# Splitting the experts' up weights once, in the time mix, instead of once per expert tile

### Which function is being tuned?

```python
y = jax.nn.gelu(jnp.einsum('bsd,fd->bsf', x, wgw) + wgb, approximate=False)
h = y * (jnp.einsum('bsd,fd->bsf', x, w1w) + w1b)        # d = 128, f = 512
out = jnp.einsum('bsf,df->bsd', h, w2w) + w2b
return (acc + out * g[..., None], None)                   # g: gate of this expert, 0 if not chosen
```

### What does the change do?

The time mix gets a second, independent stream of work, one item in each of its 16 steps. An item is one half of one expert's up weights (128x512): SyncE loads it, ScalarE rounds it, GpSimd subtracts, SyncE stores both parts to two new DRAM tensors. The experts stages load both parts (two DMAs of 512 KB for each tile in place of one), and ScalarE's copy and GpSimd's subtraction in them are gone. The load's place in SyncE's order goes from before the load of x to behind it, one step later, and it waits for the up products of the tile two before.

```diff
--- before.py
+++ after.py
@@ -162,7 +150,7 @@
             pool.memset(m.half[:], -0.5)
 
 
-def time_mix(nc, m, x, XP):
+def time_mix(nc, m, x, XP, moe_up, up_high, up_low):
 
     ctx, sb, sem = phase(nc, "tmix")
     with ctx:
@@ -188,6 +176,10 @@
         th = [sb(f"tanh_r{b}", [P, SEQ]) for b in range(2)]
         rd = sb("one_over_den", [P, SEQ])
         y = [sb(f"y_fm{b}", [P, SEQ]) for b in range(2)]
+
+        we = [sb(f"w_up{b}", [P, SEQ]) for b in range(2)]
+        weh = [sb(f"w_up_high{b}", [P, SEQ], FP32R) for b in range(2)]
+        wel = [sb(f"w_up_low{b}", [P, SEQ], FP32R) for b in range(2)]
         psT, psK, psV, psR, psO = m.banks[0:2], m.banks[2], m.banks[3], m.banks[4], m.banks[5:7]
 
         cleared, coef_a, coef_b = sem("cleared"), sem("coef_a"), sem("coef_b")
@@ -200,6 +192,8 @@
             sem("k_clamped"), sem("k_ready"), sem("tanh_ready"), sem("sigmoid_ready"), sem("kv_ready"))
         scanned, num_den, recip_done, u_ready, y_ready = sem("scanned"), sem("num_den"), sem("recip_done"), sem("u_ready"), sem("y_ready")
         o_done, xp_ready = sem("o_done"), sem("xp_ready")
+        w_in, w_out = sem("w_in"), sem("w_out")
+        w_high, w_low = sem("w_high"), sem("w_low")
         block = ctx.enter_context(nc.Block())
         W = {k: m.wa[:, i * P:(i + 1) * P] for i, k in enumerate("kvro")}
 
@@ -213,7 +207,24 @@
                     sp.wait_ge(x_in[b], h * 16)
                 sp.dma_start(tiles(m.X, i), src).then_inc(x_in[b], 16)
 
-            pipelined(sp, SEQS, (0, load))
+            def half(t, b, h):
+                cols = slice(b * SEQ, (b + 1) * SEQ)
+                return t[h][:, cols] if isinstance(h, int) else t[bass.ds(h, 1), :, cols].rearrange("a p c -> (a p) c")
+
+            def load_w(i, b, h):
+                src = half(moe_up, b, h)
+                if past(i, 1):
+                    sp.wait_ge(w_low, i)
+                sp.dma_start(we[b][:], src).then_inc(w_in, 16)
+
+            def store_w(i, b, h):
+                high, low = half(up_high, b, h), half(up_low, b, h)
+                sp.wait_ge(w_low, i + 1)
+                sp.dma_start(high, weh[b][:].bitcast(FP32)).then_inc(w_out, 16)
+                sp.dma_start(low, wel[b][:].bitcast(FP32)).then_inc(w_out, 16)
+
+            pipelined(sp, SEQS, (0, load), (5, store_w), (4, load_w))
+            sp.wait_ge(w_out, SEQS * 32)
 
         @block.gpsimd
         def _(pool):
@@ -245,7 +256,13 @@
                     pool.wait_ge(o_done, i - 1)
                 pool.tensor_tensor(y[b][:], sg[b][:], nd[:, 0, :], ALU.mult).then_inc(u_ready, 1)
 
-            pipelined(pool, SEQS, (3, mix), (4, gate), (0, rstd))
+            def w_rest(i, b, h):
+                pool.wait_ge(w_high, i + 1)
+                if past(i, 1):
+                    pool.wait_ge(w_out, i * 32)
+                pool.tensor_tensor(wel[b][:], we[b][:], weh[b][:], ALU.subtract).then_inc(w_low, 1)
+
+            pipelined(pool, SEQS, (3, mix), (4, gate), (0, rstd), (4, w_rest))
 
         @block.vector
         def _(dve):
@@ -368,7 +385,13 @@
                 act.activation(XP[:, bass.ds(i * T4, T4), :] if not isinstance(i, int) else XP[:, i * T4:i * T4 + T4, :],
                                psO[b][:].rearrange("p (j c) -> p j c", c=P), ACT.Copy).then_inc(xp_ready, 1)
 
-            pipelined(act, SEQS, (3, scale), (4, exponentials), (3, affine), (5, store), (1, normalize))
+            def w_round(i, b, h):
+                act.wait_ge(w_in, i * 16 + 16)
+                if past(i, 2):
+                    act.wait_ge(w_out, (i - 1) * 32)
+                act.activation(weh[b][:], we[b][:], ACT.Copy).then_inc(w_high, 1)
+
+            pipelined(act, SEQS, (3, scale), (4, exponentials), (3, affine), (5, store), (1, normalize), (4, w_round))
 
         @block.tensor
         def _(pe):
@@ -869,7 +892,7 @@
         sp.wait_ge(self.filled, (E + 1) * 16)
 
 
-def experts(nc, m, xs, ys, moe_up, moe_b, moe_down, tag):
+def experts(nc, m, xs, ys, up_high, up_low, moe_b, moe_down, tag):
 
 
 
@@ -879,7 +902,6 @@
     ctx, sb, sem = phase(nc, tag)
     with ctx:
         H = HID * P
-        w = [sb(f"w_up{b}", [P, 2 * H]) for b in range(2)]
         wh = [sb(f"w_up_high{b}", [P, 2 * H], FP32R) for b in range(2)]
         wl = [sb(f"w_up_low{b}", [P, 2 * H], FP32R) for b in range(2)]
         bu = [sb(f"b1_bg{b}", [P, 2 * HID]) for b in range(2)]
@@ -896,7 +918,6 @@
         psT, psG, psU, psY = m.banks[0], m.banks[1:3], m.banks[3:5], m.banks[5:7]
 
         w_in, x_in, b_in, y_out = ([sem(f"{k}{b}") for b in range(2)] for k in ("w_in", "x_in", "b_in", "y_out"))
-        wh_ready, wl_ready = sem("w_high_ready"), sem("w_low_ready")
         transposed, xh_ready, xl_ready, gate_done, up_done = (
             sem("transposed"), sem("x_high_ready"), sem("x_low_ready"), sem("gate_done"), sem("up_done"))
         gelu_done, h_ready = sem("gelu_done"), sem("h_ready")
@@ -911,10 +932,11 @@
                 return t[bass.ds(e, 1), :, :].rearrange("a p c -> (a p) c")
 
             def load_w(i, b, h):
-                src = expert(i, moe_up)
-                if past(i, 2):
-                    sp.wait_ge(wl_ready, i - 1)
-                sp.dma_start(w[b][:], src).then_inc(w_in[b], 16)
+                high, low = expert(i, up_high), expert(i, up_low)
+                if past(i, 2):
+                    sp.wait_ge(up_done, (i - 1) * HID)
+                sp.dma_start(wh[b][:].bitcast(FP32), high).then_inc(w_in[b], 16)
+                sp.dma_start(wl[b][:].bitcast(FP32), low).then_inc(w_in[b], 16)
 
             def load_x(i, b, h):
                 r = sp.value_load(m.tile_row[0:1, bass.ds(i, 1)], min_val=0, max_val=DUMMY)
@@ -934,16 +956,10 @@
                     sp.wait_ge(y_ready, i - 1)
                 sp.dma_start(wd[b][:], src).then_inc(b_in[b], 16)
 
-            pipelined(sp, XTILES, (0, load_w), (0, load_x), (1, load_biases), (1, load_down))
+            pipelined(sp, XTILES, (0, load_x), (1, load_w), (1, load_biases), (1, load_down))
 
         @block.gpsimd
         def _(pool):
-            def low(i, b, h):
-                pool.wait_ge(wh_ready, i + 1)
-                if past(i, 2):
-                    pool.wait_ge(up_done, (i - 1) * HID)
-                pool.tensor_tensor(wl[b][:], w[b][:], wh[b][:], ALU.subtract).then_inc(wl_ready, 1)
-
             def store(i, b, h):
                 pool.wait_ge(y_ready, i + 1)
                 pool.wait_ge(ids_ready, i * 2 + 2)
@@ -952,7 +968,7 @@
                     pool.indirect_dma_start(ys, bass.IndirectOffsetOnAxis(ap=ids[b][:, j:j + 1], axis=0), yt[b][:, j, :], None,
                                             bounds_check=2 * TOKENS - 1, oob_is_err=False).then_inc(y_out[b], 16)
 
-            pipelined(pool, XTILES, (1, low), (3, store))
+            pipelined(pool, XTILES, (3, store))
             for b in range(2):
                 pool.wait_ge(y_out[b], (XTILES + 1 - b) // 2 * T4 * 16)
 
@@ -976,7 +992,7 @@
             def up(chunks):
                 def part(i, b, h):
                     if chunks[0] == 0:
-                        pe.wait_ge(wl_ready, i + 1)
+                        pe.wait_ge(w_in[b], h * 32 + 32)
                         pe.wait_ge(xl_ready, i + 1)
                     for c in chunks:
                         if past(i, 1) or c > 1:
@@ -1008,12 +1024,6 @@
                 if past(i, 2):
                     act.wait_ge(up_done, (i - 1) * HID)
                 act.activation(xh[b][:], psT[:], ACT.Copy).then_inc(xh_ready, 1)
-
-            def w_high(i, b, h):
-                act.wait_ge(w_in[b], h * 16 + 16)
-                if past(i, 2):
-                    act.wait_ge(up_done, (i - 1) * HID)
-                act.activation(wh[b][:], w[b][:], ACT.Copy).then_inc(wh_ready, 1)
 
             def gelu(chunks):
                 def part(i, b, h):
@@ -1026,7 +1036,7 @@
                         act.activation(gl[c % 2][:], psG[c % 2][:], ACT.Gelu, bias=bu[b][:, HID + c:HID + c + 1]).then_inc(gelu_done, 1)
                 return part
 
-            pipelined(act, XTILES, (1, w_high), (1, x_high), (2, gelu((0, 1))), (2, gelu((2, 3))))
+            pipelined(act, XTILES, (1, x_high), (2, gelu((0, 1))), (2, gelu((2, 3))))
 
         @block.vector
         def _(dve):
@@ -1384,16 +1394,18 @@
 
 def program(nc, x, vecs, consts, wa, wb, wr, rows, moe_up, moe_b, moe_down, out):
     xs = nc.dram_tensor("expert_rows_in", [DUMMY + ROWS, ROWW], FP32, kind="Internal").ap()
+    up_high = nc.dram_tensor("expert_up_high", list(moe_up.shape), FP32, kind="Internal").ap()
+    up_low = nc.dram_tensor("expert_up_low", list(moe_up.shape), FP32, kind="Internal").ap()
     ys = nc.dram_tensor("expert_results", [2 * TOKENS, P], FP32, kind="Internal").ap()
     with ExitStack() as ctx:
         m = Memory(nc, ctx)
         setup(nc, m, vecs, consts, wa, wb, wr, rows)
         with nc.sbuf_tensor("after_time_mix", [P, TILES, P], FP32) as XP:
-            time_mix(nc, m, x, XP)
```

(5 more changed lines are left out.)

### Where does the old version spend its time?

The page is one execution under the profiler, slowest core; times in us unless marked ns, Lnnn a source line. Parts: engine busy times, 40 slices in busy tenths (PEclk is TensorE's granted clock), DMA queues, the critical chain, the costliest instruction groups (busy, mean ns, idle before and its releaser), DMA issues. The chain is left out here.

```text
span 1743.7 us, 29049 instructions
## 1 busy us (share of the span) xinstructions
PE 1389.5 (80%) x7752; PEld 1108.5 (64%) x7752; DVE 1058.7 (61%) x3083; ACT 767.6 (44%) x1148; POOL 918.9 (53%) x823
## 2 busy tenths in 40 slices
PE   3666488888559999999956888888489999999930
PEld 2334366776458888888843565656368888888830
DVE  5999667777534555554535688785445545545536
ACT  4565365555134443443325666664043443443300
POOL 4665226666645666666641246454545666565620
PEclk9788799999679999999987899896589999999975
DMA  4000001111144444444312112100244444444327
GB/s 133 1 0 0 6 9 36 36 35 35 67 152 127 138 141 126 133 144 131 124 40 59 39 49 72 56 31 32 86 152 128 131 143 126 127 145 130 110 72 226
DMA packets 117167, 153.71 MB, mean 88 GB/s; under 512 B 27014, under 2 KB 76188, under 8 KB 117106
## 3 DMA queue, kind: packets, MB, share of 16 engines
q1 hardware_dynamic: 98498, 117.99, 22.6%
q0 software_dynamic: 18176, 33.88, 5.6%
q10 hardware_dynamic: 432, 1.13, 0.2%
HBM read 110.11 MB, written 46.47 MB: 90 GB/s over the span
## 5 line engine op out<-in xcount | busy, mean ns | idle before, releaser
L952 POOL DMA_INDIRECT expert_results<-experts_y_tm,experts_places x312 | 305.0, 977 | 311.1 <-DVE experts_y_tm L1059 235.7
L1026 ACT ACTIVATE experts_gelu<-bank,experts_b_bg 128x512 f32<-128x512 f32 x312 | 214.4, 688 | 459.8 <-PE bank L974 455.9
L997 PEld LDWEIGHTS bank<-experts_w_down,experts_hidden 128*128 128x128 f32 x2496 | 290.4, 192 | 9.5 <-issue 2.7
L997 PE MATMUL bank<-experts_w_down,experts_hidden 128*128 128x128 f32 x2496 | 291.2, 275 | 1.9 <-issue 1.9
L1049 DVE SCALAR_TENSOR_TENSOR experts_hidden<-bank,experts_b_bg,experts_gelu 128x512 f32<-128x512 f32 x312 | 226.4, 745 | 102.1 <-ACT experts_gelu L1026 97.1
L972 PE MATMUL bank<-experts_x_high,experts_w_up_high 128*128 128x512 f32 x624 | 263.5, 422 | 23.4 <-DVE experts_hidden L1049 23.1
L973 PE MATMUL bank<-experts_x_low,experts_w_up_high 128*128 128x512 f32 x624 | 248.6, 398 | 0.0
L974 PE MATMUL bank<-experts_x_high,experts_w_up_low 128*128 128x512 f32 x624 | 248.3, 398 | 0.0
L945 POOL TENSOR_TENSOR experts_w_up_low<-experts_w_up,experts_w_up_high 128x1024 fp32r<-128x1024 f32 x78 | 185.4, 2377 | 35.3 <-ACT experts_w_up_high L1016 34.7
L1068 DVE TENSOR_TENSOR experts_places<-experts_to_second,experts_token_first 128x4 uint32<-128x4 f32 x78 | 59.4, 762 | 216.6 <-DMA expert_results<-experts_y_tm,experts_places 216.4
L659 POOL DMA_INDIRECT expert_rows_in<-cmix_r_normed,cmix_slot_lists x128 | 129.5, 1012 | 72.8 <-DVE cmix_slot_lists L761 36.5
(11 more groups left out here) (274 smaller groups left out, 2510.5 us busy)
## 6 DMA issues: line engine op xcount, KB each, us to landing
experts_w_up<-in_moe_up SPq DMA_DIRECT2D x78, 512.0 KB, 4.5
experts_w_down<-in_moe_down SPq DMA_DIRECT2D x78, 320.0 KB, 2.9
experts_x_tm<-expert_rows_in SPq DMA_DIRECT2D x78, 260.0 KB, 3.9
attn_y_rows<-expert_results SPq DMA_DIRECT2D x32, 256.0 KB
fin_y_rows<-expert_results SPq DMA_DIRECT2D x32, 256.0 KB, 3.1
expert_results<-experts_y_tm,experts_places POOLq DMA_INDIRECT x312, 3.4
expert_rows_in<-filler_rows SPq DMA_DIRECT2D x18, 260.0 KB, 2.6
residual<-in_x SPq DMA_DIRECT2D x16, 256.0 KB, 2.9
```

The costliest lines, as they stand in the source:

```text
L952: pool.indirect_dma_start(ys, bass.IndirectOffsetOnAxis(ap=ids[b][:, j:j + 1], axis=0), yt[b][:, j, :], None, bounds_check=2 * TOKENS - 1, ...
L997: last = pe.matmul(psY[b][:, j * P:(j + 1) * P], hd[b][:, c, j * P:(j + 1) * P], wd[b][:, c * P:(c + 1) * P], start=c == 0, stop=c == HID - 1)
L1026: act.activation(gl[c % 2][:], psG[c % 2][:], ACT.Gelu, bias=bu[b][:, HID + c:HID + c + 1]).then_inc(gelu_done, 1)
```

### What were the times without the change?

| quantity | value |
|---|---|
| median of three executions | 1748.67 us |
| span of the profiled execution (no other time of it is given) | 1743.7 us |
| PE busy | 1389.5 us, 80% |
| PEld busy | 1108.5 us, 64% |
| DVE busy | 1058.7 us, 61% |
| ACT busy | 767.6 us, 44% |
| POOL busy | 918.9 us, 53% |
| read from HBM / written | 110.11 MB / 46.47 MB |
| ACT copies to w_up_high (L1016) | x78, 82.7 us |
| POOL subtractions to w_up_low (L945) | x78, 185.4 us |

### What happened to the run time?

New time over old: 1.0769, so slower.

The changed kernel took 1881.85 us, median of four executions (1868.86 to 1889.54), against 1748.00 us before (1742.33 to 1754.18, four). The ratio is 1.0769, 95% interval 1.0717 to 1.0821: 134 us slower. The profiled execution took 1884.72 us, its span is 1882.5 us.

What follows compares the result with a forecast made beforehand. It took a scatter-to-bias ring beside TensorE to pace the experts, and DVE to bound the time mix. 1748.67 + 0 (experts) + 5 (time mix) + 2 (last stores) gave near 1755 us, between 1722 and 1800 us.

Steps and rivals of the forecast that it cites:

- A ring of scatters, landing, places, hidden, bias: Experts stages: four scatters, last landing, places, two hidden operations, bias, next scatters; TensorE, 97% busy, waits 0.26 us per tile.
- The subtraction on GpSimd holds places up: Experts tile: places ends with GpSimd's subtraction; without it places takes about 0.2 us, shortening the ring by 0.3 to 0.75 us.
- TensorE then bounds the tile and 20 us are gained: Experts stages: with the ring shorter, TensorE's wait of 0.26 us goes in each of 78 tiles, 20 us.
- I expect half of that, 0.5 us.: Experts tile: last scatter's added delay under the doubled weight load, half of about 1 us; experts give nothing or lose up to 4 us.
- The 43 us given as the strongest way to slower: Experts: last scatter delayed the full 1 us, ring 0.55 us longer, 78 tiles; about 1799 us with the time mix.
- starts about 1.1 us later: Experts tile: the up weights' load, doubled to 1 MB, starts later behind x, so is in flight with the last scatter.
- The load is in time: Experts tile: the up weights' load has about 9 us until it is needed.
- The time mix costs 5 + 2 us: Time mix: 5 us over 16 steps for GpSimd's added operation, plus 2 us for the last stores at stage end.
- the 2.72 us of before: Time mix: GpSimd's mixing operation, stretched by the scan, gets one more operation of about 1.2 us ahead of it.
- 0.3 us a step: Time mix: allowance for GpSimd's added operation in each of 16 steps, 5 us in all.

### Why was the prediction wrong?

Predicted were 1755 us and 1722 to 1800 us; measured were 1881.85 us, 134 us (7.7%) slower than the 1748.00 us before. **The main cause is the landing of the last scatter.** The experts' up weights are now loaded as two parts of 512 KB per tile, behind x, and they are in flight while the fourth of the tile's indirect DMAs writes results to DRAM. DVE's places operation waits for that landing and everything in the tile follows from it. The gap from the end of the scatter's issue to places grew from 1.6 to 3.7 us, the tile period from 10.2 to 11.9 us, which over two stages of 38 periods is 132 us. With all the bytes kept, but the high part loaded ahead of x and the low part only once the scatters had landed, the kernel took 1737.22 us beside 1745.18 before; with that order and the low part not held back, it took 1824.70 us beside 1740.74.

- *A ring of scatters, landing, places, hidden, bias sets the pace beside TensorE.* Right. In the kernel before, the mean period is the mean gap plus 8.6 us; in the changed kernel and all five experiments it is the gap plus 8.1 to 8.3 us. With the low part held back the period is 10.0 us and TensorE is 98% busy.
- *The subtraction on GpSimd holds places up, and without it the ring is 0.3 to 0.75 us shorter.* Right: places went from a mean of 0.76 us to 0.16, the ring without its gap from 8.6 to 8.2 us, at the low end of that range. The Trainium skill, page "SBUF — State Buffer", section "🔬 SBUF: two separate sides", says that a DVE operation with two SBUF inputs and a GpSimd operation that reads SBUF take an exclusive lock on a shared port pair. The trace of before agrees: places ended at 625.03 us, the subtraction at 625.00. Places in the kernel before and in the changed one (busy us, mean ns | idle before):
```profile
L1068 DVE TENSOR_TENSOR experts_places<-experts_to_second,experts_token_first 128x4 uint32<-128x4 f32 x78 | 59.4, 762 | 216.6 <-DMA expert_results<-experts_y_tm,experts_places 216.4
...
L1078 DVE TENSOR_TENSOR experts_places<-experts_to_second,experts_token_first 128x4 uint32<-128x4 f32 x78 | 12.7, 163 | 365.3 <-DMA expert_results<-experts_y_tm,experts_places 365.2
```
- *TensorE then bounds the tile and 20 us are gained, unless DMA interferes.* Shown in part, and only where the interference was taken out: with the low part's load held back, the kernel took 8 us less than the kernel before, although its time mix is some 10 us longer; by its periods the experts gained some 2 x 38 x 0.17 = 13 us of the 20. The gap was still 0.2 us longer than before, and TensorE still waited for the hidden operation in some tiles, so it was near its bound and not quite at it.
- *"I expect half of that, 0.5 us."* **This is the step that failed.** The scatter's delay was taken from the difference of the median scatter and the last one in the kernel before, 1 us, as a ceiling, and then halved. It measured 2.1 us. The difference came from a load of 512 KB that is nearly through when the last scatter is issued (37 KB of SyncE's loads were left to move in the gap, 768 KB in the changed kernel), and it said nothing of a load twice as long that runs until after the last scatter. The 43 us given as the strongest way to slower had the right mechanism and a third of its size.
- *The load "starts about 1.1 us later".* It starts 1.9 us later against the first scatter (2.4 us behind it in place of 0.5, means), and this was given no price. The runs price it, each by what it takes over the kernel before timed beside it, where the changed kernel takes 134 us. Moving the loads ahead of x left 84 us (1824.70 us), so 50 us are gone. Cutting the second load to 16 KB without moving it left 45 us (1789.96 us), 89 us gone. Both together left 26 us (1766.43 us), 108 us gone, less than the sum. Doubling the load in the kernel before, with nothing else of the change, cost 80 us (1825.36 beside 1745.18).
- *The load is in time.* Right. TensorE waits for the new low part in 2 of 78 tiles, 4.0 us in all; elsewhere what it waits for at the start of a tile's up products is the hidden operation.
- *The time mix costs 5 + 2 us.* It cost 11 us by the traces; no run isolates it. GpSimd's split operation, 1.27 us, runs just ahead of the first mixing add, which in every second step then overlaps DVE's scan and takes 3.25 us, 1.28 in the others. These are the groups by line of the changed kernel, 40 to 240 us (busy us, mean ns | idle before); the first of the two took 1.28 us before and 2.12 now, and the second, the answer to the 2.72 us of before, is shorter for it:
```profile
L248 POOL TENSOR_TENSOR tmix_x_mixed<-tmix_x_mixed,tmix_x_times_prev 128x512 f32<-128x512 f32 x14 | 29.7, 2122 | 0.0
...
L250 POOL TENSOR_TENSOR tmix_x_mixed<-tmix_x_mixed,tmix_x_times_next 128x512 f32<-128x512 f32 x14 | 21.1, 1507 | 1.1
```
In those steps the two adds take 5.2 us together where they took 4.2, TensorE starts later, and DVE, the bound, waits for it. Between 50 and 171 us it waits so in every second step, six times for 1.7 to 2.0 us, 11.5 us in all, where the kernel before has one such wait of 0.26 us. The first of them:
```profile
50.52 0.69 DVE L313 TENSOR_SCALAR tmix_k_clamped<-bank 128x512 f32<-128x512 f32 x1 [2.04 <-PE bank L414]
```
The prediction allowed 0.3 us a step; it was nothing in one step and some 1.9 us in the next.

How the delay of a scatter comes about inside the DMA engines was seen only from outside, as bytes and busy shares. In the rows below, of two stretches of one tile of the changed kernel, q1 is the queue of SyncE's loads and q0 that of GpSimd's scatters (packets, MB, share of 16 engines). First 701.3 to 706.1 us, from the fourth scatter's issue to just before places:
```profile
q1 hardware_dynamic: 423, 1.02, 63.0%
q0 software_dynamic: 64, 0.13, 7.0%
```
In the first 2.8 us of it, 701.3 to 704.1 us, q1 alone moved anything:
```profile
q1 hardware_dynamic: 222, 0.84, 90.3%
```
The Trainium skill, page "DMA: Bandwidth & Descriptors", section "Issuing engines are not separate DMA queues", says that DMAs of all issuing engines run on the same 16 engines and interleave. The trace agrees that the engines are the same ones. The section "🔬 Queues, rings and completion order" says that each engine takes turns between the queues that have work, a packet at a time. No run here shows that these turns delay the scatter: in the 2.8 us above q0 got none, and the trace does not tell whether its work was not there yet or was kept waiting.

### What carries over to other kernels?

When DMA traffic is added, ask which transfer somebody waits for at that moment, not whether there is bandwidth: at a mean DMA share of 0.51 a small scatter that closed a ring landed 2.1 us late and the kernel took 7.7% longer, while at 0.62 the same bytes, with one of the two loads issued once that scatter had landed, cost nothing. Look also at what releases the added transfer: here SyncE's queue and the scatters waited for the same DVE operation, the bias, so the loads started with the scatters. Read the critical transfer's delay for the traffic that will be there, and treat a delay seen beside a smaller load as a floor, not as a ceiling. If an operation waits for a landing, deeper buffering of what it guards might take the wait off the ring (not tried here); holding the low part back and loading the high part ahead of x sufficed.

### What did the runs show of the hardware?

- The last of four scatters, each of 128 rows of 512 bytes, had landed for its waiter 1.6 us after its issue ended in the kernel with one load of 512 KB per tile, 2.9 to 3.2 us with two loads ahead of x, and 3.7 us with two behind x (means of a stage). In seven kernels 37, 102, 191, 270, 388, 538 and 768 KB of SyncE's loads moved in that time, and it was 1.6, 1.8, 2.2, 2.4, 3.1, 2.9 and 3.7 us. The median from issue to landing moved less, from 3.4 to 4.0 us, so the page's median hides the one that matters.
- For 2.8 us of a tile (701.3 to 704.1 us) SyncE's queue took 90.3% of the DMA engines' time and the scatters' queue moved no packet.
- An issue order that differs by one entry, with the same bytes and the same waits, changed the kernel by 50 us.
- Small DVE operations lasted until a GpSimd operation ended: a copy of 128x8 elements took 3.11 us in place of 0.17 and ended with a subtraction of 2.39 us that began 0.67 us after it.
